# A fused decoder layer: the first stage reordered, the rank-16 products padded to full depth, and fifteen unread products added on TensorE

**Profiler page.** The page is one execution under the profiler, slowest core; times in us unless marked ns, Lnnn a source line. Parts: engine busy times, 40 slices in busy tenths (PEclk is TensorE's granted clock), DMA queues, the critical chain, the costliest instruction groups (busy, mean ns, idle before and its releaser), DMA issues.

```text
span 787.5 us, 10290 instructions
## 1 busy us (share of the span) xinstructions
PE 750.4 (95%) x3266; PEld 526.8 (67%) x3266; DVE 561.7 (71%) x1244; ACT 406.8 (52%) x743; POOL 234.4 (30%) x181
## 2 busy tenths in 40 slices
PE   3879999999999999999999999999999999999987
PEld 1335778787888888888888888888777434444433
DVE  5999775557798567738656763764235999999995
ACT  8794753564765345445525534542123476566541
POOL 0001221032344243234244234332111243333332
PEclk9999999999999999999999999999999999999999
DMA  7464210002313112202211220112052245656511
GB/s 220 145 223 166 80 54 1 1 15 80 107 69 121 40 41 81 83 24 81 87 34 41 84 91 14 59 35 75 1 134 67 68 106 148 162 146 160 163 55 54
DMA packets 31285, 67.26 MB, mean 85 GB/s; under 512 B 4800, under 2 KB 5184, under 8 KB 31232
## 3 DMA queue, kind: packets, MB, share of 16 engines
q1 hardware_dynamic: 31232, 66.60, 28.9%
HBM read 45.61 MB, written 4.19 MB: 63 GB/s over the span
## 4 chain that ended last, share of the span: by engine, by line
PE 67%; DVE 23%; issue 5%; ACT 3%; DMA 1%; SPq 0%; POOL 0%; DVEq 0%; ACTq 0%
PE ps L673 20%; PE ps L675 20%; PE ps L674 20%; DVE mark L1036 3%; DVE top L1015 2%; DVE pc L1112 2%; DVE x L1143 1%; DVE fin L1222 1%; DVE st L857 1%; PE ps L892 1%; PE ps L1134 1%; PE ps L644 1%; DVE stats L534 1%; DMA lb<-in_lora_attn_b 1%; DVE piece_d L393 1%
## 5 line engine op out<-in xcount | busy, mean ns | idle before, releaser
L673 PE MATMUL ps<-x_hi,w_hi 128*128 128x512 f32 x448 | 176.3, 394 | 0.1
L675 PE MATMUL ps<-x_hi,w_lo 128*128 128x512 f32 x448 | 174.8, 390 | 0.0
L674 PE MATMUL ps<-x_lo,w_hi 128*128 128x512 f32 x448 | 174.4, 389 | 0.0
L789 POOL TENSOR_TENSOR h_lo<-hf,h_hi 128x512 fp32r<-128x512 f32 x56 | 74.0, 1321 | 247.9 <-ACT h_hi L784 247.8
L798 DVE TENSOR_TENSOR acc<-acc,ps 128x512 f32<-128x512 f32 x112 | 76.5, 685 | 73.4 <-PE ps L675 73.4
L673 PEld LDWEIGHTS ps<-x_hi,w_hi 128*128 128x128 f32 x448 | 84.1, 188 | 21.7 <-issue 4.1
L777 DVE TENSOR_TENSOR hf<-hf,ps 128x512 f32<-128x512 f32 x56 | 38.4, 686 | 83.5 <-PE ps L675 83.5
L524 POOL TENSOR_TENSOR w_lo<-wt,w_hi 128x512 fp32r<-128x512 f32 x42 | 62.3, 1485 | 113.8 <-ACT w_hi L517 113.8
L675 PEld LDWEIGHTS ps<-x_hi,w_lo 128*128 128x128 f32 x448 | 84.1, 188 | 18.0
L674 PEld LDWEIGHTS ps<-x_lo,w_hi 128*128 128x128 f32 x448 | 84.2, 188 | 17.3
L673 PE MATMUL ps<-w_hi,h_hi 128*128 128x512 f32 x224 | 88.2, 394 | 2.2 <-DVE acc L724 1.4
(11 more groups left out here) (154 smaller groups left out, 1287.8 us busy)
## 6 DMA issues: line engine op xcount, KB each, us to landing
codes_sb<-in_codes SPq DMA_DIRECT2D x40, 256.0 KB, 3.1
scale_sb<-in_scale_rows SPq DMA_DIRECT2D x80, 128.0 KB, 2.9
kc<-ku SPq DMA_DIRECT2D x64, 128.0 KB, 2.4
kx<-ku SPq DMA_DIRECT2D x32, 256.0 KB, 4.3
lft<-in_lora_ft SPq DMA_DIRECT2D x14, 512.0 KB, 4.3
acc<-in_x SPq DMA_DIRECT2D x4, 1024.0 KB, 7.1
ctx<-in_ctx SPq DMA_DIRECT2D x16, 256.0 KB, 4.3
out<-fin SPq DMA_DIRECT2D x16, 256.0 KB, 2.5
```

Of the source, the lines that this page charges most:

```text
L673: nc.tensor.matmul(bank, hi, rhs_hi, start=start, stop=False)
L674: nc.tensor.matmul(bank, hi, rhs_lo, start=False, stop=False)
L675: return nc.tensor.matmul(bank, lo, rhs_hi, start=False, stop=stop)
L789: nc.gpsimd.tensor_tensor(h_lo[:, c % 2, i], hf[:, i], h_hi[:, c % 2, i].bitcast(F32), ALU.subtract).then_inc(hlo_done, 1)
```

**Timings so far.**

| what | before |
|---|---|
| time, median of three runs | 790.8 us |
| time of the profiled execution, and its span | 789.35 us, 787.5 us |
| granted clock of TensorE, mean | 0.996 |
| busy share of PE, DVE, ACT, POOL | 95%, 71%, 52%, 30% |
| share of the chain that ended last: PE, DVE | 67%, 23% |
| first product of x with M (L673) starts | 70.00 us |
| PE, DVE, ACT busy from 42 to 57 us (15 us) | 14.00, 13.57, 14.94 us |
| L655 (eye into the sum), eight records from 35.18 us | 1.05 us |
| scales of pairs 0 and 1, issued for pair 1 (L268) from 12.28 us | lands 4.0 us after its issue (median) |

**Reference program.**

```python
def _dequant(codes, scales):
    w = NF4[codes]
    ...
def _lin_lora(x, W, A, B):
    base = jnp.einsum('bsh,oh->bso', x, W)
    lora = jnp.einsum('bsr,or->bso', jnp.einsum('bsh,rh->bsr', x, A), B)
    return base + lora
...
q = _lin_lora(x, _dequant(codes_attn[0], scales_attn[0]), lora_A_h[0], lora_B_attn[0])
k = _lin_lora(x, _dequant(codes_attn[1], scales_attn[1]), lora_A_h[1], lora_B_attn[1])
v = _lin_lora(x, _dequant(codes_attn[2], scales_attn[2]), lora_A_h[2], lora_B_attn[2])
attn = (q + k + v) / 3.0
o = _lin_lora(attn, _dequant(codes_attn[3], scales_attn[3]), lora_A_h[3], lora_B_attn[3])
x1 = x + o
g = _lin_lora(x1, _dequant(codes_gu[0], scales_gu[0]), lora_A_h[4], lora_B_gu[0])
u = _lin_lora(x1, _dequant(codes_gu[1], scales_gu[1]), lora_A_h[5], lora_B_gu[1])
h = jax.nn.silu(g) * u
d = _lin_lora(h, _dequant(codes_down, scales_down), lora_A_down, lora_B_down)
return x1 + d
```

**Modification.**

- The rank-16 products read all 128 rows of their tile, of which rows 16 to 127 are set to zero by a memset ahead of the load. They write banks 6 and 7 for pair 0 and banks 4 and 5 for pair 1, and the second no longer waits for the first addition.
- Both additions come behind pair 1 on VectorE.
- Seven products of a tile of ones, which nobody reads, stand in front of the rank-16 products on TensorE, and eight behind.
- Pair 3 and pair 4 are no longer added on VectorE; TensorE multiplies both. The waits for the buffers follow from this. The product of L500 moves behind pair 5.

```diff
+    def pe_warm(pe, n):
+
+        ones = x_lo[:, 0, 0:CH].bitcast(F32)
+        pe.wait_ge(ones_set, 1)
+        for _ in range(n):
+            nc.tensor.matmul(ps[:, 0], ones[:, 0:P], ones, start=True, stop=True)
+
+    def fold_bank(p):
+
+        return 6 - 2 * p
+
     def pe_attn_lora(pe, p):
         if p == 0:
             pe.wait_ge(lattn_in, 48)
-        else:
-            pe.wait_ge(att_folded, p)
         for i in (2 * p, 2 * p + 1):
-            mm = nc.tensor.matmul(ps[:, 6 + i % 2], lo4[0:R, 0, i * P:(i + 1) * P], lo4[0:R, 1],
+            mm = nc.tensor.matmul(ps[:, fold_bank(p) + i % 2], lo4[:, 0, i * P:(i + 1) * P], lo4[:, 1],
                                   start=True, stop=True)
...
     def dve_pair(dve, p):
...
-        elif p in (4, 6, 7):
-            dve.wait_ge(summed_in, p // 2 - 1 + p % 2)
-        elif p in (5, 8):
-            dve.wait_ge(kv_summed, p // 3)
+        elif 4 <= p < 8:
+            dve.wait_ge(summed_in, p - 3)
+        elif p == 8:
+            dve.wait_ge(kv_summed, 1)
...
     def pe_mt(pe, p):
-        if p in (4, 7):
-            pe.wait_ge(kv_summed, p // 3)
+        if p == 7:
+            pe.wait_ge(kv_summed, 1)
...
@@ sync @@
+            sp.wait_ge(padded, 1)
             for dst, src in ((lo4[0:R], lora_attn_o), (la3[0:QKV], lora_attn_a), (lb3, lora_attn_b)):
@@ gpsimd @@
+            nc.gpsimd.memset(x_lo[:, 0, 0:CH].bitcast(F32), 1.0).then_inc(ones_set, 1)
+            nc.gpsimd.memset(lo4[:], 0.0).then_inc(padded, 1)
@@ vector @@
                 dve_pair(dve, p)
-                if p < 2:
-                    dve_attn_fold(dve, p)
                 if p == 1:
+                    dve_attn_fold(dve, 0)
+                    dve_attn_fold(dve, 1)
...
-                if p in (4, 7):
+                if p == 7:
                     dve_kv(dve, p)
@@ tensor @@
+            pe_warm(pe, 7)
             pe_attn_lora(pe, 0)
             pe_attn_lora(pe, 1)
+            pe_warm(pe, 8)
             pe_t(pe)
             pe_mt(pe, 2)
             pe_mt_eye(pe)
-            pe_mt_adapters(pe)
+            pe_mt(pe, 3)
             x_turn(pe, 0)
             x_turn(pe, 1)
             pe_mt(pe, 4)
             pe_mt(pe, 5)
+            pe_mt_adapters(pe)
             x_turn(pe, 2)
             x_turn(pe, 3)
             pe_mt(pe, 7)
```

More of the change, by code:

```diff
@@ L216, in build @@
     CORR, MISC, QW, GATHER, ROUTE, KW = 0, 1, 2, 4, 5, 6
-    started = sem("started")
+    started, ones_set, padded = sem("started"), sem("ones_set"), sem("padded")
     eye_in_s, lora_in, nat_in = sem("eye_in"), sem("lora_in"), sem("nat_in")
@@ L482, in dve_attn_fold @@
         dve.wait_ge(al_ready, p + 1)
-        nc.vector.tensor_tensor(w3[:, 2 * p:2 * p + 2], pair_of(p)[:], ps[:, 6:8],
-                                ALU.add).then_inc(att_folded, 1)
+        nc.vector.tensor_tensor(w3[:, 2 * p:2 * p + 2], pair_of(p)[:],
+                                ps[:, fold_bank(p):fold_bank(p) + 2], ALU.add).then_inc(att_folded, 1)
     def pe_t(pe):
```

**After the run.** About level: a run takes 0.25% less time than it did.

The changed kernel takes 788.84 us (median of 12 runs, 787.39 to 790.37); the kernel before, run beside it, takes 790.63 (12 runs, 789.74 to 792.3). The ratio is 0.9975, with a 95% interval of 0.9965 to 0.9985: faster by 0.25%, or 1.8 us by the medians.

A forecast was written before the change was run, and what follows sets the result against it. VectorE was taken to bound the first stage, then TensorE: 3.2 us go on VectorE, 0.5 us of waiting returns, TensorE's limit leaves about 0.9, so 790.8 - 0.9 = 789.9 us, range 788.7 to 791.1.

The forecast's parts named there:

- VectorE bounds the stage, and its end moves the end of the kernel one for one: First stage, 14 to 59 us: waits run through VectorE almost without gap; gain or loss at its end reaches kernel's end whole.
- On VectorE 1.96 us of idle time and a 1.23 us addition go: VectorE, first stage: idle time ahead of the first addition and the addition of pairs 3 and 4 vanish, 3.2 us together.
- The scales of pair 1 cost 0.5 us of new waiting: VectorE reaches pair 1's scaling at about 16.3 us; scales issued from 12.3 and 12.9 us land 4.0 us later: 0.5 us wait.
- TensorE takes over as the limit, and its last product of the stage starts at 60.2 us: End of first stage: TensorE, working from 25.6 us, starts its last product (L644) at 60.2 us instead of 61.12.
- the forecast 34.6: TensorE work from 25.6 us, in us: four products of 7.0, eye 1.0, corrections 3.5, two turned x of 1.05.
- the forecast 25.6 us: When pair 2 is ready on VectorE: 27.1 less 1.96 of idle time plus 0.5 of new waiting.
- So about 0.9 us stays, 789.9 us: Whole kernel: of 3.2 us saved on VectorE about 0.9 remains, 790.8 less 0.9 giving 789.9 us.
- The likeliest case, no change within 0.2%: Whole kernel time staying within 0.2% of before: chance 0.58, against 0.31 for faster and 0.11 for slower.
- The clock may stay low through the unread products, 798 us: TensorE's early products take some 30 us at the lower clock; pair 2's product starts 9 us late; slower by over 0.2%: 0.11.

**Why the prediction was right or wrong.**

**The outcome and its cause.** The change made the kernel faster by 0.25% (ratio 0.9975, 0.9965 to 0.9985), 790.63 to 788.84 us. The larger part comes from TensorE no longer standing idle in the first stage. Before the change it waits for VectorE at two places, 1.4 us at 41 us and 3.8 us at 56 us; the change puts a fourth product there instead of an addition on VectorE, and TensorE is busy from 27 us on. Three runs show it. The kernel before with nothing but six unread products in these two idle stretches, VectorE untouched, took 788.37 us against 791.48 (ratio 0.9963). The changed kernel with the addition back on VectorE, and so with the idle stretches back, took 790.09 us against 791.2 for the kernel before. The same kernel with the stretches filled took 787.37 us against 791.48.

What such a stretch costs is a fall of the granted clock to the 1.2 GHz level behind it: with the addition back on VectorE the product behind the first stretch took 10.16 us at a clock of 0.50, and with the stretch filled 7.13 us at 1.00. That the kernel before pays for the same falls in its usual executions is concluded, not seen: its only trace has a clock of 1.00 through the whole stage. For it stand the result of the filling and an estimate. The median span of 33 timed executions of the kernel before is 789.4 us; less the 717.7 us that follow the stage in traces with a fall at 760 us, its stage ends near 71.7 us, 1.7 us later than in the trace. Not all of the 3.1 us of the filling belongs to this stage: three of its five executions had a mean clock of 0.999, the profiled one among them, whose trace has no fall at 760 us either; that is worth about 1 us. Nor do falls of the granted clock account for all of the kernel before: four of its executions had a mean clock of 0.998 and still took 789.56 to 791.35 us, which stays open.

The smaller part is the order of the work on VectorE. With the idle stretches filled in both, the kernel with the new order of the additions took 787.37 us and the one with the old order 788.37, and their stages end at 69.03 and 69.90 us. (They also differ in the padding, the banks, the fifteen unread products and one of the filling products.) With so few runs (six and five) the intervals of the two ratios overlap (0.9937 to 0.9963 and 0.9951 to 0.9975).

On keeping the clock up, the table in the Trainium skill, page "TensorE: Matmul & The Clock Gate", section "Why this matters for your kernels", advises against long idle gaps of TensorE between bursts of products; the kernel before with its gaps filled agrees, with 3.1 us for six products.

**"VectorE bounds the stage, and its end moves the end of the kernel one for one": right.** Over eight traces of the two kernels and their variants the span is the end of the stage (the start of the first product of x with M) plus 716.5 to 717.9 us, where that end itself ranged from 68.2 to 75.6 us. The rest of that spread is a fall of the clock at 760 to 770 us, which costs about a microsecond when it comes.

**"On VectorE 1.96 us of idle time and a 1.23 us addition go": right in the trace**, but the first was almost paid back at once. **"The scales of pair 1 cost 0.5 us of new waiting": right mechanism, size wrong.** The wait measured 1.87 us in the trace of the changed kernel and 1.1, 1.2 and 1.4 us in three variants with the same order. The forecast took 4.0 us from issue to landing, a median over two transfers; in the changed kernel's trace the landing came 5.2 us after the second issue. With the scales loaded early into a region of their own the kernel took 787.88 us, 1.0 us less than the changed one.

**"TensorE takes over as the limit, and its last product of the stage starts at 60.2 us": right mechanism.** The four products, the eye, the turns and the corrections took 34.24 us (26.95 to 61.19) against the forecast 34.6; the start came 1.35 us later than the forecast 25.6 us, almost all of it through the scales. As forecast, pair 7 on VectorE waited for the end of pair 5's product, 1.04 us. VectorE alone was said to be ready a microsecond sooner than TensorE; by the prediction's own terms it is 1.8 us (3.2 less 0.5, against the 0.9 that TensorE leaves). By the rows of the two traces the net is +0.07 us where 0.9 us of gain was forecast.

**"So about 0.9 us stays, 789.9 us": this is the step that failed.** The sum put at nothing what the idle stretches of TensorE cost, and so what it brings to close them: the 3.8 us ahead of the second turn of x stand in the rows that it was worked out from, without a price. The runs put 3.1 us on filling the two stretches in the kernel before and 2.7 us in the kernel with the addition back (790.09 to 787.37). The sum also took the profiled execution of the kernel before as the usual one. It had a clock of 1.00 through the whole first stage and took 789.35 us, 1.4 us below the lowest of the three times given with it (790.72 to 790.92) and near the low end of the 33 timed beside the experiments (789.3 to 793.1). That the measured 788.84 us falls inside the stated range is luck: the wait for the scales was taken too short and the clock was left out, and the two errors went against each other. The likeliest case, no change within 0.2%, did not come.

**"The clock may stay low through the unread products, 798 us": did not happen.** The seven in front took 8.17 us; the weight loads come every 0.85 us up to 4.9 us and every 0.43 us from 5.5 us on, which is the step from the lower to the upper level, and what followed ran at the upper one. (The sum of this case counted the corrections' product at the upper level; by its own terms, with that product at the lower one, pair 2 would start some 12 us late and not 9.) But the gain does not hang on the unread products: without all fifteen the kernel took 789.07 us, the same within the intervals.

**What to carry to other kernels.**

Compare the time of the profiled execution with the timed runs before adding up rows: when it lies outside them or at their edge, something that the trace does not show can be as large as the difference. The mean granted clocks of all runs are a hint whether it is the clock, and no more: a fall counts in them whether it delays anything or not. An idle stretch of TensorE in front of its critical work is not free slack; filling it with work, or with products that nobody reads, may be worth more than shortening the engine that it waits for (here 2.7 to 3.1 us for the filling, 1.0 us for the new order on VectorE). And when a wait is removed, look at what the next instruction needs and when that was issued: here a transfer took back 1.87 of 1.96 us in one trace, and 1.1 to 1.4 us in three others.

**What the runs showed of the hardware that was not expected.**

- A fall of the granted clock to 0.50 followed an idle stretch of 2.41 us of TensorE in two traces (the product behind it at 9.95 and 10.16 us instead of 7.13), one of 3.33 us in the same two, and one of 4.33 us in the change without its unread products; an idle stretch of 3.82 us passed without one in the profiled execution of the kernel before. So the same idle time does not always bring it, and one trace is not enough to tell.
- One fall, at 59.5 us in the change without its unread products, came though TensorE had been busy since 20.9 us. What set it off stays open; it was not tried.
- At the start of the kernel the granted clock does not show the lower level: in the kernel before it reads 1.00 from 20 to 28 us, where eight records of the corrections' product take 6.41 us, and in the changed kernel eight such records take 3.63 us at the same reading.
- The kernel before with five unread products between and behind its rank-16 products, which it read zero-padded to full depth, had its corrections' product at 3.63 us instead of 6.41 and was slower by 0.14% (1.0002 to 1.0026). The idle stretch ahead of the product of pairs 3 and 4 grew from 1.36 to 2.41 us, about half of it because TensorE came earlier and half because VectorE came later.
